# One table for the order of all items and the PSUM bank of every use

**Profiler page.** One profiled execution on the slowest core, in us unless ns is written; L12 is line 12 of the kernel. 1 busy time (PEld: TensorE's weight loads), 2 busy tenths in 40 slices (PEclk: granted clock), 3 DMA queues, 4 the chain that ended last, 5 costly groups with the idle time before them and its releaser, 6 DMA issues. The chain is left out here.

```text
span 8561.2 us, 117629 instructions
## 1 busy us (share of the span) xinstructions
PE 6808.2 (80%) x37009; PEld 3527.4 (41%) x37009; DVE 4917.3 (57%) x8724; ACT 4308.8 (50%) x6027; POOL 1116.7 (13%) x876
## 2 busy tenths in 40 slices
PE   6888888888888888888888888888888888888612
PEld 3444444444444444444444444444444444444300
DVE  5555555555555555555555555555555555555578
ACT  4555555555555555555555555555555555555300
POOL 2011111111110011111111110111111111101100
PEclk8888888888888888888888888889888888888755
DMA  3222222222222322222223322222222222232302
GB/s 96 59 63 52 57 61 51 48 61 57 63 59 60 63 54 55 61 58 52 52 55 63 63 56 63 53 56 61 57 49 56 55 63 63 56 63 57 102 30 98
DMA packets 288895, 513.65 MB, mean 60 GB/s; under 512 B 35856, under 2 KB 91664, under 8 KB 287632
## 3 DMA queue, kind: packets, MB, share of 16 engines
q1 hardware_dynamic: 288144, 504.43, 26.6%
HBM read 303.22 MB, written 196.61 MB: 58 GB/s over the span
## 5 line engine op out<-in xcount | busy, mean ns | idle before, releaser
L832 DVE TENSOR_REDUCE neg_max<-ring 128x2 f32<-128x1024 f32 (+3 forms) x2176 | 2221.8, 1021 | 2218.0 <-PE ring L1069 1316.2
L659 ACT ACTIVATE probs<-ring 128x1024 f32<-128x1024 f32 (+3 forms) x2176 | 1877.5, 863 | 1888.3 <-PE ring L1096 973.7
L1096 PE MATMUL ring<-q_stack,k_stack 50*128 50x512 f32 (+3 forms) x4352 | 1075.6, 491 | 992.5 <-ACT probs L659 786.6
L1013 PE MATMUL o_bank<-probs,values 128*32 128x512 f32 (+3 forms) x8712 | 1217.3, 637 | 2.9 <-PEq L1217 2.9
L1096 PEld LDWEIGHTS ring<-q_stack,k_stack 50*128 50x128 f32 x4352 | 438.5, 198 | 1834.5 <-ACT probs L659 1022.4
L1036 PE MATMUL ring<-xt,wf 128*128 128x512 f32 x2240 | 1115.7, 644 | 0.7 <-ACT xt L1260 0.7
L1059 PE MATMUL ring<-k_stack,q_stack 48*128 48x512 f32 (+3 forms) x4352 | 932.5, 424 | 201.3 <-DVE neg_max L832 192.2
L611 POOL TENSOR_TENSOR rstd<-var_eps,half_neg 128x4 f32<-128x4 f32 x136 | 138.1, 1016 | 4582.5 <-DVE var_eps L887 4582.5
L1036 PEld LDWEIGHTS ring<-xt,wf 128*128 128x128 f32 x2240 | 441.8, 208 | 638.9 <-issue 486.8
L691 ACT ACT_TABLE_LOAD x272 | 349.0, 1283 | 649.4 <-PE ring L1036 649.4
L997 PE MATMUL ring<-xt_hi,wh 128*128 128x512 f32 x1224 | 583.1, 476 | 40.1 <-ACT probs L659 40.1
(11 more groups left out here) (195 smaller groups left out, 9272.9 us busy)
## 6 DMA issues: line engine op xcount, KB each, us to landing
qk_dram<-qk SPq DMA_DIRECT2D x272, 512.0 KB, 2.8
q_stack<-qk_dram SPq DMA_DIRECT2D x816, 128.0 KB, 4.9
k_stack<-qk_dram SPq DMA_DIRECT2D x816, 128.0 KB, 7.1
out<-x_in SPq DMA_DIRECT2D x35, 512.0 KB, 2.9
res_dram<-xr SPq DMA_DIRECT2D x34, 512.0 KB, 3.4
x_in<-in_x SPq DMA_DIRECT2D x34, 512.0 KB, 3.4
xr<-in_x SPq DMA_DIRECT2D x34, 512.0 KB, 5.4
x_in<-res_dram SPq DMA_DIRECT2D x34, 512.0 KB, 3.2
```

The lines of the kernel that those rows point to most:

```text
L659: nc.scalar.activation(probs[:, u % 2, 2 * jp:2 * jp + 2, q0:S], pair(use)[:, :, q0:S], ACT.Exp, scale=SCALE).then_inc(freed(use), 1)
L832: nc.vector.tensor_reduce(neg_max[:, hf, g, qt, :, at], pair(use)[:, :, 0:keys], AX.X, ALU.max, negate=True).then_inc(freed(use), 1)
L1013: last = nc.tensor.matmul(o_bank[32 * j:32 * j + 32, q0:S], values[:, layer, kt, h * VW:h * VW + 32], probs[:, u % 2, j, q0:S], start=kt = ...
L1096: last = nc.tensor.matmul(pair(use)[:, side, q0:S], k_stack[r, hf, pr, kt * P:(kt + 1) * P], q_stack[r, hf, pr, q0:S], start=True, stop=no ...
```

**Starting point.**

| what | value |
|---|---|
| time, median of 3 | 8523.84 us (8515.62 to 8525.07) |
| profiled execution, its own time | 8563.02 us |
| span of the profile | 8561.2 us |
| granted TensorE clock, mean | 0.861 |
| TensorE busy | 6808.2 us (80%) |
| VectorE busy | 4917.3 us (57%) |
| ScalarE busy | 4308.8 us (50%) |
| GpSimd busy | 1116.7 us (13%) |

**Computes.**

```python
# layer 0, causal
cq = _gelu(x @ wq + bq); ckv = _gelu(x @ wkv + bkv)
q = _gelu(concat([cq @ wqc + bqc, rope(x @ wqr + bqr)]))
k = _gelu(concat([ckv @ wkc + bkc, rope(x @ wkr + bkr)]))
out = softmax(where(causal, -inf, q @ k.T * scale)) @ v @ wo + bo
# feed-forward 0: router (sigmoid, top 2 of 8), 4 expert MLPs with silu, identity and relu experts, a conv of 4 taps
# layer 1: plain attention over x @ Wqkv + bqkv
# feed-forward 1
input_acts_seq = gelu(einsum('bsd,nd->bsn', x, input_patterns)).mean(axis=1)   # 2048 patterns
# top 256, a second layer of gelus, top 128, softmax, a third layer, top 256, one row added to every token of a sequence
```

**Patch.**

`RING_BANKS`, the rings, `LEAD`, `REST` and `order()` go. A table gives all items of an iteration in their order, with the first bank of each use behind `@` (one digit for each use), so that any pair or single use may stand in any of the seven banks. The masks of layer 0 become items `sm` and `tm`; the `s` and `t` of layer 0 now only take the banks and do the score matmuls, and the readers on VectorE and ScalarE stand at `sm` and `tm`. All items `fills`, `c`, `qc`, `kc` and `turned`, which hold the gelus, stand between `tm01131` and `t10000`; between them are scores of layer 1 (`s1...`), splits and a few `pv`. The arithmetic and the sizes of all instructions are as before.

```diff
-RING_BANKS = {"att": range(0, 4), "rest": range(4, 7)}
-LEAD = 10
...
-        for k in range(32 * half, 32 * half + 32):
-            items += [step_of(k), lead_of(k)]
...
+TABLE = """
+t00000 tm00000@3 stats2
+t00001 tm00001@1 y10@4 var2 pv1113 h111
+t00010 tm00010@0 n111@3
+t00011 tm00011@1 pv0000 xh2 y11@4
...
+t01130 turn0@56 tm01130@0 pv0111 s1013@3
+t01131 tm01131@0 s1020@0 s1021@5 c@2 s1022@3 fills0@06 load11 low_c fills1@41 s1023@2 m100@4 s1030@0 s1031@5 fills2@43 s1032@1 s1033@5 qc@4 fills3@34 s1100@0 kc@6 split00 split01 fills4@20 qr@5 pv0112 s1101@0 s1102@3 fills5@62 s1103@5 s1110@0 qs@2 pv0113 s1111@5 s1112@0 h011 kr@3 ks@4 fills6@26 n011@1 s1113@2 fills7@56 turned0 s1120@4 turned1 s1121@1 v00@6 m101@0 split10 split11
+t10000@4 v01@1 y00@6
+t10001@4 y01@2 s1122@0
+t10010@4 s1123@2 s1130@4 o00@6 o01@0
+t10011@3
+t10020@5 s1131@1 pv1000 pv1001
+t10021@3
+t10030@5 var1 pv1002
+t10031@3 s1132@1 xh1
...
+t11130@2
+t11131@0 s0032 sm0032@5 simple pv1112
+"""
...
+PLACED = [item_of(word) for word in TABLE.split()]
+ORDER = [item for item, _ in PLACED]
...
+PLACE = {u: k for i, banks in PLACED for u, k in zip(uses_of(i), banks, strict=True)}
...
                     if kind == "s":
-                        joined = here and ORDER[here - 1][:2] == ("t", 0) and i[0] == 0
-                        if not joined:
-                            scores(item)
-                        if i[0] == 0:
-                            mask_scores(item)
...
+                    elif kind == "sm":
+                        layer, hf, pr, qt = i
+                        for side in range(2):
+                            last = nc.tensor.matmul(pair((layer, "s", hf, pr, qt))[:, side, qt * P:(qt + 1) * P], identb[:, :],
+                                                    mask_q[:, :], start=False, stop=True)
+                        last.then_inc(ring_filled, 1)
...
+                    elif kind == "tm":
+                        layer, hf, g, kt, jp = i
+                        for side in range(2):
+                            last = nc.tensor.matmul(pair((layer, "t", hf, g, kt, jp))[:, side, kt * P:(kt + 1) * P],
+                                                    identb[:, :], mask_k[:, :], start=False, stop=True)
+                        last.then_inc(ring_filled, 1)
```

More of the change, by code:

```diff
@@ L72 @@
 R_COLS = 1088
-RING_BANKS = {"att": range(0, 4), "rest": range(4, 7)}
 BEHIND = 3
 TURNS = B + BEHIND - 1
-STEPS = 2 * 2 * 2 * TT * 2
-LEAD = 10
 NORMS = (2, 3, 0, 1)
[L84 to L92, removed]
 def group_of(G):
     return G // 4, G // 2 % 2, G % 2
[L100 to L106, removed]
[3 rows of a table removed]
[L110 to L116, removed]
@@ L146 @@
-ORDER = order()
+TABLE = """
[3 more added lines that the diff above has]
+t00011 tm00011@1 pv0000 xh2 y11@4
+t00020
+t00021 pv0001 tm00020@0 tm00021@2 s0033 sm0033@5 o10@1 load01
+t00030 s0100 tm00030@5 pv0002 sm0100@2
+t00031 tm00031@4 m001@0 s0101 pv0003 sm0101@5 h000 o11@3 out turn2@14
+t00100
+t00101 bias1 tm00100@2 tm00101@5 s0102 sm0102@0 s0103 sm0103@3 qk00@2 pv0010
+t00110 tm00110@3 s0110 sm0110@0 s0111 sm0111@5 s0112 sm0112@0
+t00111 tm00111@3 s0113 sm0113@5 s0120 sm0120@0 qk01@4
@@ new lines @@
+t00120 tm00120@5 s0121
+t00121 tm00121@0 pv0011
+t00130 tm00130@5 sm0121@2 m010@0
+t00131 tm00131@5 load10 n000@2 pv0012 pv0013 h001 s0122 s0123 sm0122@4 sm0123@0 qk10@6 qk11@4 v10@2 s0130 res sm0130@0
+t01000 tm01000@3 s0131 sm0131@0 s0132 sm0132@5 s0133 sm0133@2
+t01001 tm01001@0 v11@5 var3 n001@0
+t01010 tm01010@1 pv0100 m011@6 s1000@3
+t01011 tm01011@5 xh3
+t01020 tm01020@2
+t01021 s1001@4 tm01021@0 s1002@2 pv0101
+t01030 tm01030@0
+t01031 tm01031@5 s1003@0 pv0102 pv0103 h010
+t01100 tm01100@5 turn3@23
@@ new lines @@
+t01101 tm01101@4
+t01110
+t01111 x_load xr_load tm01110@2 stats0 var0 bias0 tm01111@0 s1010@5 pv0110 s1011@2 n010@0
+t01120 xh0 tm01120@5 s1012@3
+t01121 res_load tm01121@1
+t01130 turn0@56 tm01130@0 pv0111 s1013@3
+t01131 tm01131@0 s1020@0 s1021@5 c@2 s1022@3 fills0@06 load11 low_c fills1@41 s1023@2 m100@4 s1030@0 s1031@5 fills2@43 s1032@1 s1033@5 qc@4 fills3@34 s1100@0 kc@6 split00 split01 fills4@20 qr@5 pv0112 s1101@0 s1102@3 fills5@62 s1103@5 s1110@0 qs@2 pv0113 s1111@5 s1112@0 h011 kr@3 ks@4 fills6@26 n011@1 s1113@2 fills7@56 turned0 s1120@4 turned1 s1121@1 v00@6 m101@0 split10 split11
@@ new lines @@
+t10000@4 v01@1 y00@6
[6 more added lines that the diff above has]
+t10031@3 s1132@1 xh1
+t10100@5 m110@3 pv1003 h100 s1133@4
+t10101@1 turn1@36
+t10110@4 m111@1 n100@2 taps logits@3 g0@4 router@6 u0@2 pv1010 hid0
+t10111@5
+t10120@3 g1@0
+t10121@1
+t10130@3
+t10131@5 pv1011 pv1012
+t11000@3
+t11001@1 route load00 pv1013
+t11010@4 h101
+t11011@2 u1@1 down0@60 hid1 g2@1 u2@3 down1@52 s0000 sm0000@3 pv1100
+t11020@0
@@ new lines, with item_of @@
+t11021@5 s0001 sm0001@2 s0002 sm0002@0 s0003 sm0003@3 pv1101
+t11030@1
+t11031@5 s0010 sm0010@3 pv1102
+t11100@2 s0011 sm0011@0 s0012 sm0012@5 hid2 pv1103 n101@2 s0013 sm0013@0 h110 s0020 sm0020@3 g3@5 u3@6
+t11101@1 down2@54 hid3
+t11110@2 s0021
+t11111@0 sm0021@5 pv1110 s0022 sm0022@3 m000@2
+t11120@5 s0023 sm0023@0
+t11121@2 s0030 sm0030@4 n110@2 down3@03 conv@14 relu0 relu1 relu2 pv1111 s0031 relu3 sm0031@5
+t11130@2
+t11131@0 s0032 sm0032@5 simple pv1112
+"""
+def item_of(word):
+    name, _, banks = word.partition("@")
+    kind = name.rstrip("0123456789")
+    return (kind, *(int(d) for d in name[len(kind):])), tuple(int(d) for d in banks)
@@ L155, in uses_of @@
     kind, *i = item
-    if kind in ("t", "s", "m", "n", "y"):
+    if kind in ("sm", "tm") or kind in ("s", "t") and i[0]:
+        return [(i[0], kind[0], *i[1:])]
+    if kind in ("m", "n", "y"):
         return [(i[0], kind, *i[1:])]
@@ L187, in reader_of @@
     return "act" if kind in ("f", "c", "qc", "kc", "t", "m", "logits", "router") else "dve"
-def ring_of(use):
-    return "att" if kind_of(use) in ("s", "t") else "rest"
 def width_of(use):
-    return 2 if ring_of(use) == "att" else 1
+    return 2 if kind_of(use) in ("s", "t") else 1
 RING = [u for i in ORDER for u in uses_of(i)]
@@ L650, in _ @@
                     kind, *i = item
-                    if kind == "t":
+                    if kind == "tm" or kind == "t" and i[0]:
                         layer, hf, g, kt, jp = i
@@ L825, in _ @@
                     kind, *i = item
-                    if kind == "s":
+                    if kind == "sm" or kind == "s" and i[0]:
                         layer, hf, pr, qt = i
@@ L1046, in channels @@
                             [xt(cc) for cc in range(CC)]).then_inc(ring_filled, 1)
[L1048 to L1071, removed]
                 def from_comp(use, at):
@@ L1079, in _ @@
                     if kind == "s":
-                        joined = here and ORDER[here - 1][:2] == ("t", 0) and i[0] == 0
-                        if not joined:
-                            scores(item)
-                        if i[0] == 0:
-                            mask_scores(item)
+                        layer, hf, pr, qt = i
+                        causal = layer == 0
+                        use = (layer, "s", hf, pr, qt)
+                        keys = (qt + 1) * P if causal else S
+                        if (pr, qt) == (0, 0):
+                            wait_for(pe, stacked[hf], b, 24 if hf == layer else 12)
+                        wait_free(pe, b, use)
+                        for side in range(2):
+                            r = slice(side * SIDE, side * SIDE + PARTS)
+                            last = nc.tensor.matmul(pair(use)[:, side, 0:keys], q_stack[r, hf, pr, qt * P:(qt + 1) * P],
+                                                    k_stack[r, hf, pr, 0:keys], start=True, stop=not causal)
+                        if not causal:
+                            last.then_inc(ring_filled, 1)
+                    elif kind == "sm":
+                        layer, hf, pr, qt = i
+                        for side in range(2):
+                            last = nc.tensor.matmul(pair((layer, "s", hf, pr, qt))[:, side, qt * P:(qt + 1) * P], identb[:, :],
+                                                    mask_q[:, :], start=False, stop=True)
+                        last.then_inc(ring_filled, 1)
                     elif kind == "t":
                         layer, hf, g, kt, jp = i
-                        causal = layer == 0
                         use = (layer, "t", hf, g, kt, jp)
-                        q0 = span(causal, kt)
+                        q0 = span(layer == 0, kt)
                         pr = 2 * g + jp
@@ L1096, in _ @@
                             last = nc.tensor.matmul(pair(use)[:, side, q0:S], k_stack[r, hf, pr, kt * P:(kt + 1) * P],
[L1097 to L1103, removed]
+                                                    q_stack[r, hf, pr, q0:S], start=True, stop=layer == 1)
+                        if layer:
+                            last.then_inc(ring_filled, 1)
+                    elif kind == "tm":
```

(4 more changed lines are left out.)

**After the run.** The kernel now needs 12.1% less time.

| | before | after |
|---|---|---|
| time, median | 8519.73 us (8513.03 to 8525.07, 4 runs) | 7470.25 us (7468.24 to 7537.31, 4 runs) |
| span of the profiled execution | 8561.2 us | 7535.5 us |
| granted TensorE clock, mean | 0.861 | 0.903 |
| TensorE busy / idle in the span | 6808.2 / 1753.0 us | 6475.0 / 1060.5 us |
| ScalarE busy | 4308.8 us | 3339.2 us |

The ratio of the times is 0.879, 95% interval 0.8748 to 0.8832. The profiled execution of the kernel after took 7537.31 us, the longest of its four; the traces are compared span with span. Idle is the span less the busy time: of the 1025.7 us between the spans 692.5 us are less idle time of TensorE and 333.2 us less busy time, with 37009 matmuls in both.

A forecast was written before the change was run, and what follows sets the result against it. TensorE's work and buffer waits bound the loop. About 10 us fewer waits plus 4 to 5 us from the clock, less 2 us for handovers, net 12.5 of 245 us per iteration: 8524 becomes 8100 us, range 7800 to 8420.

The forecast's parts named there:

- TensorE's work and its waits for buffers bound the loop: Steady loop: TensorE busy 5849.91 of 7000 us at clock 0.88, some 40 us idle of an iteration of about 245.
- exps hold TensorE up through the ring and the table loads: Transposed scores land on the pair just left, and table loads hold up ScalarE's exps; TensorE waits 23.1 us per iteration.
- the term of the sum that said 10 of the 28.8 us of waits: TensorE's waits for ScalarE's exps and VectorE's maxima, 28.8 us per iteration: about 10 us expected to go.
- they cost only where an exp was waited for: ScalarE's table loads: 21 fewer are 27 us per iteration, on the path only where an exp was waited for.
- The clock term: TensorE's granted clock in the loop: fewer pauses raise it from 0.88 to about 0.90, saving 4 to 5 us per iteration.
- The 2 us for tighter handovers: Some bank handovers get tighter, as layer 1's first three transposed scores stand on one pair; returns 2 us per iteration.
- The way to the other side: Crowded banks and in-order engines wait, maxima pile up among gelus, clock stays low: 5 us more per iteration, 8690 us; slower 0.13.

**Why the prediction was wrong.**

The forecast was 8100 us, with a range of 7800 to 8420, and the kernel took 7470.25 us. The measured corners, by the order of the items, the ScalarE table loads per iteration and the banks:

| order | loads | banks | median us | ratio to before |
|---|---|---|---|---|
| old | 25 | rings of four and three | 8520, 8545, 8551 | 1 |
| old | 1 | rings | 8115 | 0.949 |
| old | 25 | longest unused of seven | 8279 | 0.969 |
| old | 1 | longest unused of seven | 7815 | 0.915 |
| new | 3 | rings | 8329 | 0.976 |
| new | 25 | table | 8270 | 0.970 |
| new | 25 | rings | 9276 | 1.086 |
| new | 3 | table | 7470 | 0.879 |

Rings give each use the next bank of its own four or three; "longest unused" puts it where the last use is longest ago, in any of the seven; "table" is the table of the change. The 1 load of the old order was reached by computing the gelus as tanh; the 25 loads of the new order by one-element gelus put ahead of 11 exps of an iteration.

The main cause of the 12.1% is that exps hold TensorE up far less: its waits for them fell from 826.7 to 216.6 us. That took two things: the table loads between exps are gone, and the banks are chosen over all seven, so that TensorE less often needs a bank that an exp still reads. Both alone, put into the old order, bring these waits to 206.9 us and take 736 us off the time (8551 to 7815 us), about two thirds of the gain. The other 345 us (7815 to 7470 us; 304 us if each kernel is taken by its ratio to the kernel before of its own round) are what the new order with its own bank table adds. They do not come from exps: waits for maxima fell from 276.5 to 46.7 us there, those for the rows of maxima in a DMA and for the merged heads from 247.5 to about 1 us, and 268.9 us of new waits took part of that back. Order and bank table were not split: the 7815 us kernel used a simple rule for the banks, did not have the causal masks as items of their own, and had tanh in the place of gelu.

The order without the free banks is no gain: with 3 loads and the rings it took 8329 us, where the old order with 1 load and the rings took 8115.

- The direction was right: faster was forecast, and the ratio is 0.879.
- That TensorE's work and its waits for buffers bound the loop was right. Between the two profiles its idle time fell by 692.5 us and its busy time by 333.2 us, which is the whole difference of the spans.
- That exps hold TensorE up through the ring and the table loads was right, and each is shown alone: 430 us without the loads, 266 us with free banks.
- The step that failed is the term of the sum that said 10 of the 28.8 us of waits per iteration for exps and maxima would go. Over all rows of the waits they went from 1018.9 to 263.3 us, 22.2 us less per iteration. The forecast said of the loads that they cost only where an exp was waited for, and gave no figure for how often that is. The loads alone, taken out of the old order, are worth 12.7 us of time per iteration (430 over 34), as much as the whole forecast gain of 12.5, and the banks alone 7.8 (266 over 34). Singly they are 696 us in the run and together 736, so they add up instead of covering the same wait.
- The sum had no term for the other waits. Those for the rows of maxima in a DMA and for the merged heads fell by 7.4 us per iteration, and three new ones brought 7.9: routing on VectorE (136.9 us in the run), a wait with no visible releaser (93.7) and a DMA of keys (38.3). That these nearly cancel is luck.
- The clock term was mis-sized as well. The prediction had 0.90 in the steady loop and 4 to 5 us per iteration; the loop shows 0.93, and TensorE's busy time fell by 9.8 us per iteration (333.2 over 34).
- The 2 us for tighter handovers stood for the first three transposed scores of layer 1, which share one pair of banks. In each of twelve iterations the second of them waited 1.07 to 1.09 us and no wait is put down to the third, so this term was about twice too large. Together: 20.4 us less idle and 9.8 us less busy are 30.2 us per iteration, where 12.5 had been forecast.
- The way to the other side that was named, a crowded table whose reuses wait and maxima that pile up, did not come: waits for maxima fell, and the clock rose. What can be seen of such a loss is in the rings, not in the table: the new order with the rings and with 25 loads took 9276 us.

The second transposed score of layer 1 in the kernel after, in one of these iterations (start, duration, instruction, idle before it):

```profile
4053.84 0.50 PE L1091 MATMUL ring<-q_stack,k_stack 50*128 50x512 f32 x2 [1.08 <-ACT probs L666]
```

The largest of the new waits in the kernel after, VectorE and TensorE at the end of the routing (start, duration, instruction, idle before it):

```profile
4095.12 1.01 DVE L826 TENSOR_SCALAR cw<-cw 128x16 f32<-128x16 f32 x1
4096.16 0.69 DVE L959 SCALAR_TENSOR_TENSOR moe<-moe,ring 128x512 f32<-128x512 f32 x1
...
4096.91 0.38 PE L1004 MATMUL ring<-wh,qk 128*128 128x256 f32 x1 [3.83 <-DVE moe L959]
```

The router's chain of small operations on VectorE ends at 4096.1, the product that frees the bank follows, and TensorE has stood for 3.83 us.

**What to carry to other kernels.**

Price a buffer and a held-up producer together. Here freeing the rings gave 266 us in the old order, and giving them back in place of the bank table cost 859 us in the new one; 24 table loads were worth 430 us in the old order, and 22 put ahead of exps in the new one cost 800. So a part tried alone in the old kernel said little of its worth in the new one, though neither pair of figures differs by the order alone. Look also at waits that the change is not aimed at: a new order moved some 250 us of them away and brought 269 us of others.

When an engine in program order waits for a short operation of another, look at what stands ahead of that operation on its own engine: a one-element activation of 0.20 us held the next exp up for 2.8 us, as it brought two table loads with it. Where the waits of the bounding engine shrink, read the granted clock in both profiles as well: a third of this gain (333 of 1026 us between the profiles) was less busy time of the same matmuls, at a mean clock of 0.903 instead of 0.861.

**What the runs showed of the hardware.**

The granted clock does not follow the idle share alone. The kernel before was idle 1753.0 of 8561.2 us (20.5%) at a mean clock of 0.861; the new order with the old rings and with 25 table loads per iteration was idle 1852.8 of 9272.2 us (20.0%) at 0.795, and its TensorE was busy 611 us longer for the same 37009 matmuls. Thirty microseconds in a row of that kernel stood at 0.50, the 1.2 GHz level, with TensorE busy 7.37 to 9.51 of each ten. Which pauses bring that about was not separated. The Trainium skill, "TensorE: Matmul & The Clock Gate", section "What's actually happening", says that the throttled state is the default and that activity releases it. The direction agrees with these traces: the kernel with the least idle time, 1060.5 us, has the highest clock, 0.903.

A switch of ScalarE's tables cost 1283 ns and nothing visible beyond it. In the new order with one-element gelus ahead of some exps, the exp before ended at 4006.41 us, the load began at 4006.43, the tiny gelu at 4007.72, the load back at 4007.93 and the exp at 4009.22. The Trainium skill, "ScalarE: Activation LUTs", section "What ACT_TABLE_LOAD costs", gives the same 1283 ns for the load and about 1380 ns of drain besides, for every switch to a different set. The drain does not show in this trace, and the measurement decides.

Tanh and exp share a table here: with the loop's gelus computed as tanh, the loads fell from 25 to 1 per iteration, and that one stands at an exp in every turn. Why it stays is not shown.
